# An attention loop regrouped from one pair of heads to two, with GpSimd normalising by four operations a pair

## The diff under test

The loop goes by steps of two pairs (four steps a batch). In a step TensorE computes both pairs' scores, then Z of two steps ago, Q/K of the next two pairs, one V part for two token tiles, the small products, a quarter of the output projection of three steps ago, and the transposes of the step before. Q/K now uses the banks of the scores SC[0], V and the small products use SC[1], and the output projection has PJ to itself. VectorE copies every second pair's Q/K. Copies of V and Z are 512 wide. `x_plus_y` goes from VectorE to ScalarE. GpSimd normalises a pair with one `tensor_tensor` and three `tensor_scalar`, each over 256 elements, in the step that made it. The layer norm's moments come from `bn_aggr`, the routing needs fewer operations and starts later (two batches behind throughout), and logits and ranks are read from PSUM by their users without a copy first.

```diff
 # GpSimd
+            def normalise(b, p):
+                pool.wait_ge(rsum_ready, at(b, p) + 1)
+                q = p % 4
+                v = prob[q][:].rearrange("p h c k -> p (h c) k")
+                nc.gpsimd.tensor_tensor(v[:, 0:1, :], v[:, 0:1, :], bc(rsum[q][:, 0:1], SEQ), ALU.mult)
+                for k in range(1, 4):
+                    ins = nc.gpsimd.tensor_scalar(v[:, k, :], v[:, k, :], rsum[q][:, k:k + 1], None, ALU.mult)
+                ins.then_inc(prob_ready, 1)
-                        nc.gpsimd.tensor_tensor(v, v, bc(rsum[q][:], SEQ), ALU.mult).then_inc(prob_ready, 1)
+                for s in range(NS):
...
+                    if valid(b):
+                        normalise(b, 2 * s)
+                        normalise(b, 2 * s + 1)
...
+                    if valid(zb):
+                        z_low(zb, zs)
+                    if s == 3 and valid(b - 2):
+                        route_scatter(pool, 1, 0)
 # ScalarE
+                for s in range(NS):
...
+                    if valid(b):
+                        for i in range(2):
+                            for h in range(2):
+                                exps(b, 2 * s + i, h)
+                    if valid(nb):
+                        qk_copy(nb, 2 * ns)
...
+                        z_high(zb, zs)
+                    if valid(tb):
+                        probT_even(tb, 2 * ts)
...
+                        nc.scalar.activation(V[:, :, s * SEQ:(s + 1) * SEQ],
+                                             VPS[:].rearrange("p (t c) -> p t c", t=BT), ACT.Copy).then_inc(v_ready, 1)
...
+                        z_full(zb, zs)
...
+                        probT_even(tb, 2 * ts + 1)
 # VectorE
+                for s in range(NS):
...
+                        maxima(b, 2 * s)
...
+                        maxima(b, 2 * s + 1)
...
+                    if s == 3 and valid(b - 2):
+                        route_pick(dve, 1, b - 2)
+                        route_weight(dve, 1, b - 2)
+                    if valid(b):
+                        inverse_sums(b, 2 * s)
+                        inverse_sums(b, 2 * s + 1)
+                    if valid(nb):
+                        qk_copy(nb, 2 * ns + 1)
+                    if valid(tb):
+                        probT_odd(tb, 2 * ts)
...
+                        read_ranks(dve, 1, b - 2, RANKS)
+                    if s == 3 and valid(b - 1):
+                        add_attention(b - 1, 1 - par)
+                    if s == 3 and valid(b - 2):
                         route_final(dve, 1, b - 2)
...
+                        probT_odd(tb, 2 * ts + 1)
 # TensorE
+                for s in range(NS):
...
+                        pe.wait_ge(qk_even, k + 1)
+                        pe.wait_ge(qk_odd, k + 1)
+                        if not is_step0(b, s):
+                            pe.wait_ge(exp_done, 2 * g - 2)
+                        pe_scores(b, 2 * s)
+                        if not is_step0(b, s):
+                            pe.wait_ge(v_ready, k)
+                            pe.wait_ge(exp_done, 2 * g)
+                        wait_mb_free(b)
+                        pe_scores(b, 2 * s + 1)
+                    if valid(zb):
+                        pe_z(zb, zs)
+                    if valid(nb):
+                        pe.wait_ge(exp_done, 2 * g + 1)
+                        pe_qk(nb, 2 * ns, par if ns else 1 - par)
+                        pe.wait_ge(exp_done, 2 * g + 2)
+                        pe_qk(nb, 2 * ns + 1, par if ns else 1 - par)
+                    if valid(tb):
+                        pe_transpose_probs(tb, 2 * ts)
+                    if valid(b):
+                        pe.wait_ge(exp_done, 2 * g + 3)
+                        pe_v(b, s, par)
+                        pe.wait_ge(exp_done, 2 * g + 4)
...
+                    middle(b, s, par)
+                    if valid(ob):
+                        pe_o(ob, os_)
+                    if valid(tb):
+                        pe_transpose_probs(tb, 2 * ts + 1)
```

More of the change, by code:

```diff
@@ L96, in __init__ @@
                 self.n, self.ring = n, ring
-                small = ("mean", "diff", "m2", "var", "amul", "lmax",
-                         "cmax", "rank", "base", "keep", "den", "rden", "d1", "d2", "d3")
-                wide = ("dlt", "exl", "cand", "hotf", "lg", "rkp", "rk", "rsel", "bsel")
+                small = ("amul", "lmax",
+                         "cmax", "rank", "base", "over", "den", "rden", "half", "d1")
+                wide = ("dlt", "exl", "cand", "rk", "rsel", "bsel")
                 self.tiles = {k: [sb(f"r{f}_{k}{q}", [P, n]) for q in range(ring)] for k in small}
@@ L164, in macaron_kernel @@
         zl = sb("zl", [P, NPAIR, SEQ], F32R)
-        zf = [sb(f"zf{i}", [P, SEQ]) for i in range(2)]
+        zf = [sb(f"zf{i}", [P, 2 * SEQ]) for i in range(2)]
         SC = [[ctx.enter_context(nc.psum_tensor(f"SC{i}{h}", [P, 512], F32)) for h in range(2)] for i in range(2)]
@@ L245, in route_stats, with route_var @@
             ins.then_inc(s["first"], 1)
[L246 to L253, removed]
+        def route_var(dve, f, i):
+            r, s, n = rt[f], R[f], rt[f].n
+            mv, vars_ = r("mv", i), r("vars", i)
+            for j in range(n):
+                ins = nc.vector.bn_aggr(mv[:, j, :], r("st", i)[:, j, :])
+            ins.then_inc(s["stats"], 1)
+            dve.wait_ge(s["stats"], i + 1)
+            nc.vector.tensor_scalar(vars_[:, 0:n], mv[:, :, 1], EPS, None, ALU.add).then_inc(s["vare"], 1)
+            dve.wait_ge(s["vare"], i + 1)
+            nc.vector.scalar_tensor_tensor(vars_[:, n:2 * n], vars_[:, 0:n], EPS, mv[:, :, 1], ALU.mult,
                                            ALU.add).then_inc(s["var_ready"], 1)
@@ L308, in read_ranks @@
[L308 to L314, removed]
+            dve.wait_ge(s["hots"], i * 3 + 3)
+            nc.vector.tensor_tensor(r("hot", i)[:], cand, bc(r("cmax", i)[:], NE), ALU.is_equal) \
+                .then_inc(s["hot_ready"], 1)
@@ L323, in route_final, with read_ranks @@
+        def read_ranks(dve, f, i, ranks):
+            r, s, n = rt[f], R[f], rt[f].n
+            fin, b = s["final"], i * N_FINAL
+            dve.wait_ge(s["rank_ps"], i + 1)
             if is_first(i):
@@ new lines, in read_ranks, with route_final @@
+            dve.wait_ge(fin, b + 6)
+            nc.vector.tensor_tensor(r.seen[:], ranks[:, n, :], r.seen[:], ALU.add).then_inc(s["rank_read"], 1)
+        def route_final(dve, f, i):
+            r, s = rt[f], R[f]
+            fin, b, row = s["final"], i * N_FINAL, r("row", i)
+            nc.vector.tensor_tensor(r("rsel", i)[:], r("rk", i)[:], r("hot", i)[:], ALU.mult).then_inc(fin, 1)
+            dve.wait_ge(fin, b + 7)
+            nc.vector.tensor_reduce(r("rank", i)[:], r("rsel", i)[:], AX.X, ALU.add).then_inc(fin, 1)
+            dve.wait_ge(fin, b + 8)
+            nc.vector.tensor_scalar(r("over", i)[:], r("rank", i)[:], float(CAP), float(NOSLOT), ALU.is_ge,
+                                    ALU.mult).then_inc(fin, 1)
+            nc.vector.tensor_tensor(r("d1", i)[:], r("rank", i)[:], r("base", i)[:], ALU.add).then_inc(s["slot"], 1)
+            nc.vector.scalar_tensor_tensor(row[:, :, ROW_WT], r("rank", i)[:], float(CAP), r("half", i)[:], ALU.is_lt,
+                                           ALU.mult).then_inc(s["id_set"], 1)
@@ L527, in seq, with steps_back, next_step, step_of @@
             return slice(BT * b, BT * b + BT) if isinstance(b, int) else bass.ds(BT * b, BT)
-        def back(b, p, k):
-            return (b, p - k) if p >= k else (b - 1, p - k + NPAIR)
-        def fwd(b, p):
-            return (b, p + 1) if p + 1 < NPAIR else (b + 1, 0)
+        def steps_back(b, s, k):
+            return (b, s - k) if s >= k else (b - 1, s - k + NS)
+        def next_step(b, s):
+            return (b, s + 1) if s + 1 < NS else (b + 1, 0)
+        def step_of(b, s):
+            return NS * b + s
+        def is_step0(b, s):
+            return isinstance(b, int) and b == 0 and s == 0
         @block.sync
@@ new lines, in probT_even, with z_high @@
+            def probT_even(b, p):
+                g = at(b, p)
+                act.wait_ge(pT_ps, 2 * g + 1)
+                if not (isinstance(b, int) and g < 2):
+                    act.wait_ge(z_ps, step_of(b, p // 2))
+                nc.scalar.activation(probT[p % 2][0].rearrange("p j q -> p (j q)"), PT[0][:],
+                                     ACT.Copy).then_inc(pT_even, 1)
+            def z_high(b, s):
+                k = step_of(b, s)
+                act.wait_ge(z_ps, k + 1)
+                if not is_first(b):
+                    act.wait_ge(o_part, k - NS + 1)
+                if not (isinstance(b, int) and k < 2):
+                    act.wait_ge(z_lo, k - 1)
+                nc.scalar.activation(zh[:, 2 * s:2 * s + 2, :].rearrange("p a q -> p (a q)"), Z[:], ACT.Copy)
@@ new lines, in z_full, with x_plus_y @@
+            def z_full(b, s):
```

(192 more changed lines are left out.)

415 lines of the change are left out of this document (126 added, 289 removed).

## The program it belongs to

```python
# attention, x is [16, 256, 128]
q = einsum('bsd,hdk->bhsk', x, w_q); k = ...; v = ...      # per head [256, 64]
weights = softmax(einsum('bhqk,bhmk->bhqm', q, k) * scale)
z = einsum('bhqm,bhmk->bhqk', weights, v)                  # heads side by side: [256, 1024]
return x + z @ w_o
# routed layer: layer norm, logits over 8 experts, top 1, rank of the token within its expert
# (kept if rank < 256), expert = gelu(t @ wi) @ wo, weighted by the softmax
# whole
x = x + 0.5 * ffn(layernorm(x))
x = x + attn(layernorm(x))
x = x + 0.5 * ffn(layernorm(x))
```

## Where the time went without the edit

| | before |
|---|---|
| time, median of 3 runs | 822.21 us |
| the profiled execution: time, span | 822.5 us, 820.0 us |
| TensorE busy | 760.7 us (93%) |
| weight loads busy | 572.6 us (70%) |
| VectorE busy | 582.7 us (71%) |
| ScalarE busy | 590.3 us (72%) |
| GpSimd busy | 471.6 us (58%) |
| mean granted TensorE clock | 0.957 |

### Profiler output for the unedited kernel

One profiled execution on the slowest core, in us unless ns is written; L12 is line 12 of the kernel. 1 busy time (PEld: TensorE's weight loads), 2 busy tenths in 40 slices (PEclk: granted clock), 3 DMA queues, 4 the chain that ended last, 5 costly groups with the idle time before them and its releaser, 6 DMA issues.

```text
span 820.0 us, 18238 instructions
## 1 busy us (share of the span) xinstructions
PE 760.7 (93%) x5674; PEld 572.6 (70%) x5674; DVE 582.7 (71%) x1700; ACT 590.3 (72%) x1854; POOL 471.6 (58%) x397
## 2 busy tenths in 40 slices
PE   5864979999999999999999999999999999998794
PEld 3833946777777777777777777777777777776384
DVE  6751528568787787878787877877888787857362
ACT  3651318879788888887888888797978888886231
POOL 4773524655656566656565757565666566565243
PEclk8575999999999999999999999999999999999897
DMA  8951510000000000000000000000000000000130
GB/s 237 327 179 57 174 50 6 3 7 2 28 2 26 2 26 0 26 1 23 0 23 8 12 6 10 7 11 8 10 9 7 9 1 9 2 9 1 53 91 26
DMA packets 38051, 30.48 MB, mean 37 GB/s; under 512 B 4539, under 2 KB 34958, under 8 KB 37985
## 3 DMA queue, kind: packets, MB, share of 16 engines
q1 hardware_dynamic: 32448, 23.14, 9.8%
q0 software_dynamic: 4096, 5.94, 2.2%
q10 hardware_dynamic: 1440, 0.69, 0.3%
HBM read 15.41 MB, written 18.97 MB: 42 GB/s over the span
## 4 chain that ended last, share of the span: by engine, by line
PE 54%; issue 16%; POOL 16%; DVE 7%; DMA 3%; ACT 2%; ACTq 1%; POOLq 0%; DVEq 0%; SPq 0%
PE SC L1101 10%; PE Z L1123 9%; PE PT L1021 7%; POOL shared L639 7%; PE PJ L1005 4%; POOL zl L625 4%; POOL disp L353 3%; PE Z L1035 3%; PE PJ L1043 2%; PE PJ L1006 2%; PE PJ L1007 2%; PE PJ L1044 2%; PE PJ L1045 2%; ACT shared L721 1%; PE PJ L414 1%
## 5 line engine op out<-in xcount | busy, mean ns | idle before, releaser
L639 POOL TENSOR_TENSOR shared<-shared,rsum 128x1024 f32<-128x1024 f32 x128 | 243.0, 1898 | 232.3 <-DVE rsum L877 190.9
L721 ACT ACTIVATE shared<-SC,nbias 128x256 f32<-128x256 f32 x512 | 236.9, 473 | 0.0
L868 DVE TENSOR_REDUCE nbias<-SC 128x2 f32<-128x512 f32 x256 | 164.4, 683 | 88.9 <-PE SC L1101 88.9
L1021 PE MATMUL PT<-ident,shared 128*128 128x128 f32 x1024 | 148.0, 274 | 2.6 <-POOL shared L639 2.6
L1101 PE MATMUL SC<-QK 64*128 64x256 f32 x1024 | 145.2, 402 | 0.8 <-ACT shared L721 0.8
L1123 PE MATMUL Z<-X 128*64 128x256 f32 x1024 | 138.8, 392 | 0.2 <-ACT zf L736 0.2
L1021 PEld LDWEIGHTS PT<-ident,shared 128*128 128x128 f32 x1024 | 117.3, 142 | 3.7 <-POOL shared L639 3.7
L721 ACT ACTIVATION_READ_ACCUMULATOR shared<-SC,nbias 128x1 f32 x512 | 105.7, 206 | 0.0
L716 ACT ACTIVATE QK<-PJ 128x512 f32<-128x512 f32 x128 | 76.5, 598 | 39.7 <-PE PJ L1007 39.7
L1101 PEld LDWEIGHTS SC<-QK 64*128 64x128 f32 x1024 | 88.2, 186 | 23.3 <-issue 1.3
L625 POOL TENSOR_TENSOR zl<-zf,zh 128x256 fp32r<-128x256 f32 x128 | 93.5, 731 | 6.8 <-ACT zf L736 6.7
(11 more groups left out here) (175 smaller groups left out, 1557.7 us busy)
## 6 DMA issues: line engine op xcount, KB each, us to landing
disp<-empty SPq DMA_DIRECT2D x8, 516.0 KB, 6.8
wqk<-disp SPq DMA_DIRECT2D x12, 258.0 KB, 2.9
X<-in_x_dram SPq DMA_DIRECT2D x4, 512.0 KB, 6.9
ewo<-in_wo_dram SPq DMA_DIRECT2D x8, 256.0 KB, 8.3
x_dram<-shared SPq DMA_DIRECT2D x4, 512.0 KB, 7.4
X<-in_wi_dram SPq DMA_DIRECT2D x8, 256.0 KB, 5.6
shared<-x_dram SPq DMA_DIRECT2D x16, 128.0 KB, 2.1
out_dram<-r_row SPq DMA_DIRECT2D x16, 128.0 KB, 1.8
```

The source lines that it names most:

```text
L639: nc.gpsimd.tensor_tensor(v, v, bc(rsum[q][:], SEQ), ALU.mult).then_inc(prob_ready, 1)
L721: ins = nc.scalar.activation(prob[p % 4][:, h, c, :], SC[p % 2][h][:, c * SEQ:(c + 1) * SEQ], ACT.Exp, bias=nbias[p % 4][:, k:k + 1], accu ...
L868: nc.vector.tensor_reduce(nbias[p % 4][:, 2 * h:2 * h + 2], SC[p % 2][h][:].rearrange("p (c k) -> p c k", c=2), AX.X, ALU.max, negate=True ...
L1021: ins = nc.tensor.transpose(PT[h][:, j * SEQ + c * P:j * SEQ + (c + 1) * P], prob[tp % 4][:, h, c, j * P:(j + 1) * P], ident[:])
```

## Measured

New time over old: 0.9718, so faster.

The changed kernel takes 799.43 us (median of 4 runs, 798.25 to 799.6) against 822.0 us for the kernel before on the same chip: a ratio of 0.9718, 95% interval 0.9701 to 0.9735, or 22.6 us less. The prediction was 797 us.

The account below looks back on a forecast made before the run. TensorE, busy 99.68 of 100 us, was taken to bound the attention loop. Terms of -26 us in the loop, about -3 before it, +2 after it and +2 for new stalls gave 822 - 25 = 797 us, range 779 to 816.

Parts of the forecast that it names:

- What TensorE's stream gains: Attention loop: grouping two pairs saves TensorE switches between kinds of matmul, -0.4 us for each of 64 steps, -26 us.
- GpSimd (forecast 1.9 us a pair, far from setting the pace): Normalisation in the loop: four operations of 475 ns keep 1.9 us a pair, 5.2 us with Z's low part, step 9.4.
- New stalls: Whole kernel: an allowance of +2 us for waits that the changed kernel newly brings.
- The strongest way to the other side: Each batch's last step: TensorE waits 2.5 us for VectorE's last probability copy, 40 us against 25, 837 us; slower had 0.12.
- Before and behind the loop: Outside the loop: shorter VectorE routing chains give about -3 us before it, later routing of last batches +2 us after.

## Review

### Why the prediction was right, and where its terms were wrong

**The outcome and its main cause.** The kernel went from 822.0 to 799.43 us because TensorE, which was 99% busy in the loop at full clock, does the same matmuls (5674 in both) in fewer, longer groups of one kind. Scores, Z, Q/K, V and transposes of two pairs take 7.89 us of its stream instead of 8.82. That the order costs time was tested on a regrouped kernel with one normalisation a pair and one VectorE copy moved ahead: with Z and Q/K of the two pairs mixed again in each step, nothing else changed, it went from 787.9 to 807.0 us, and the stretch of Z and Q/K from 3.41 to 3.84 us. With scores and Z mixed, their stretch went from 3.80 to 4.24 us. The Trainium skill, TensorEngine Tiling (Array Packing), Key Properties, says that changing the tiling mode drains TensorE. The traces agree: scores run on 64 rows, Z in 64 columns and the rest on the whole array, and some 0.2 us is lost at each passage between these (five passages less gave 0.93 us, two more cost 0.43 and 0.44 us). They do not tell the drain from other costs of a passage. The other parts of the change (the PSUM banks, the wider copies, the shorter routing) had no run of their own; what each is worth is not shown.

**What TensorE's stream gains (forecast 0.4 us a step, 26 us).** This term was about half its size. From start to start on the two timelines, the groups of two pairs take 0.93 us less and the divided output projection 0.08 us more, 0.85 us a step and 54 us in all. Q/K saved 0.27 us instead of 0.18, V 0.12 instead of 0.10; scores, Z and transposes were allowed 0.2 us together, for two switches, and saved 0.54. Counted by the part of the array that is used, five passages went, at 0.19 us each.

**GpSimd (forecast 1.9 us a pair, far from setting the pace).** This step failed. The prediction took a quarter of the 1024-element operation, 475 ns, for every one of the four. The short `tensor_tensor` took 607 ns and the `tensor_scalar` 929 ns, 3.39 us a pair, 1.8 times the forecast. It was said that GpSimd had to take twice as long before it set the pace; it took nearly that, was busy 92% of the loop, and TensorE waited for the low part of Z once a batch. With four `tensor_tensor` instead, 2.45 us a pair, the kernel took 787.1 us, a ratio of 0.9555 against 0.9718: the three `tensor_scalar` cost 13 us. In the old loop the changed kernel's four operations alone (one `tensor_tensor`, three `tensor_scalar`) made the kernel 53 us slower, 877.8 against 824.2 us. The part that the change is named for gave nothing and took some of the gain back.

**New stalls (forecast 2 us).** Too small. Of 54 us that the stream had to give, the loop shortened by 31.8, and TensorE's idle time in it grew by about the rest, from 3.7 to 25.4 us. The waits for GpSimd's low part of Z are 17.8 us of that. Taking them away gave 10 us and not 18: with four `tensor_tensor` the loop is 581.4 us long against 591.4 and has none of these waits, but TensorE is idle 19.8 us in it, 11.1 of them ahead of Z.

**The strongest way to the other side (VectorE's routing work ahead of the last copy, 2.5 us a batch).** The mechanism is real and the price was too high. In the changed kernel itself the waits of Z for that copy do not show in the loop. With one long normalisation a pair in the changed kernel, which then took 795.7 us, Z waited 1.33 us at a batch's end for it, and putting the copy ahead of the routing's end took the kernel from 795.7 to 787.9 us. The 1.1 us wait for ScalarE's exponentials that then appeared was not pursued.

**Before and behind the loop (forecast -3 and +2 us).** The loop's scores start 2.2 us earlier, near enough. The drain grew by 11.2 us, from 24.7 to 35.9, and this term was missed by 9 us. The last batches' routing now runs one behind the other. As a step is two pairs long, more of the attention is also left to do there: 149 matmuls against 115. The chain of waits in the changed kernel shows it (start, length, what):

```profile
719.30 2.71 POOL shared L622 x3
722.01 1.24 POOL zl L628
723.25 0.14 issue
...
726.95 3.70 PE Z L1111 x16
...
738.43 1.04 POOL disp L348
739.47 0.30 issue
739.78 0.98 POOL disp L348
740.75 1.08 POOL r_rstd L248
```

The two scatters of one batch stand ahead of the power that the last batch's norm needs, and a Z that takes 1.95 us in the loop takes 3.7 us here, as the granted clock was 0.50 while it ran, half of the loop's 1.00; over the whole drain it was 0.83, where before it was 0.96. GpSimd's slower form is a small part: with four `tensor_tensor` the drain still takes 34.0 us. No run moved the routing back, so how much of the rest each part costs stays open.

In sum: -2.2 - 31.8 + 11.2 + 0.4 = -22.4 us between the two spans. The forecast of -25 was near by luck: a stream gain twice as large was paid away to waits, for GpSimd above all, and to the drain.

### What to carry to other kernels

When TensorE is 99% busy at full clock, look at the distance from group to group on its timeline: if groups of one kind are only a few matmuls long, doing two units at a time can give several per cent with no matmul less. Count the passages between whole-array, 64-row and 64-column matmuls; here each cost some 0.2 us. Cost each new form of a GpSimd operation at its own size; neither a fraction of a longer one nor a neighbour's form will do. When an engine stops being the limit, expect the next wait close behind: here it took 25 of 30 us expected from a quicker GpSimd, and over half of what moving a VectorE copy ahead was to bring.

### What was not expected of the hardware

- GpSimd's `tensor_scalar` by a per-partition scalar over 128x256 f32 took 929 ns; the `tensor_tensor` with a broadcast operand of the same size took 607 to 612 ns, and over 128x1024 1.89 us. The form with the smaller second operand was the slower by half.
- VectorE's product of two SBUF tiles of 128x16 took 0.17 us beside GpSimd's `tensor_scalar` operations, 0.46 us (median) beside `tensor_tensor` operations of 0.61 us, and 1.88 us beside one of 1.89 us, where it ended within 0.1 us of it. The Trainium skill, SBUF — State Buffer, Who interferes with whom, says that a VectorE instruction with two SBUF inputs contends with a GpSimd instruction that reads SBUF, that the shared ports are an exclusive lock, and that the order of issue decides who blocks. The traces agree for `tensor_tensor` on GpSimd. Beside its `tensor_scalar` they are mixed: this product was not held up, but in the timeline of the changed kernel it began 0.4 us into an operation of 0.93 us, and another VectorE product of two SBUF tiles, of 128x2, took 0.44 us (median) there against 0.16 us in the kernel with one operation a pair, where GpSimd stood idle beside it. So the length of one GpSimd operation counts beside the total: four of 612 ns a pair gave 787.1 us, one of 1891 ns gave 795.7 us.
